# Experts' down product: plain fp32 operands in place of a hi/lo split in three products

### Which function is being tuned?

```python
E, K, D, H, CAP = 64, 2, 512, 256, 1024
scores = sigmoid(xf @ gate_w.T)
top_scores, top_idx = top_k(scores, K)
...
buf = zeros((E, CAP, D)).at[flat_e, pos].set(x_pairs, mode='drop')
h = silu(einsum('ecd,edh->ech', buf, w1)) * einsum('ecd,edh->ech', buf, w3)
y = einsum('ech,ehd->ecd', h, w2)
...
routed = (y_pairs.reshape(-1, K, D) * top_scores[..., None]).sum(axis=1)
shared = silu(xf @ sw1) * (xf @ sw3) @ sw2
out = x + shared + routed
```

### What does the change do?

The down product multiplies the landed fp32 weights `w2_raw` and a plain fp32 copy of the turned h rows, in one product for each of the two blocks of k in place of three. ScalarE copies turned h into the first half of `hid[:, s]` in place of a cast into `ht_hi`; VectorE's low part of h, and both parts of w2, are gone. The down product now waits for the landing of w2 itself, and the w2 load waits for the down product of the tile two back.

```diff
--- before.py
+++ after.py
@@ -246,11 +246,11 @@
         w13_loaded = [sem(f"w13_loaded{s}") for s in range(2)]
         w2_loaded = [sem(f"w2_loaded{s}") for s in range(2)]
         xg_in = [sem(f"xg_in{s}") for s in range(2)]
-        w13h, w13l, w2h, w2l = sem("w13h"), sem("w13l"), sem("w2h"), sem("w2l")
+        w13h, w13l = sem("w13h"), sem("w13l")
         ext_ready, exh_ready, exl_ready, h13_ready, sil_ready, eh_ready = (
             sem("ext_ready"), sem("exh_ready"), sem("exl_ready"), sem("h13_ready"), sem("sil_ready"), sem("eh_ready"))
-        eht_ready, ehth_ready, ehtl_ready, ey_ready, ey_evac = (
-            sem("eht_ready"), sem("ehth_ready"), sem("ehtl_ready"), sem("ey_ready"), sem("ey_evac"))
+        eht_ready, ehth_ready, ey_ready, ey_evac = (
+            sem("eht_ready"), sem("ehth_ready"), sem("ey_ready"), sem("ey_evac"))
         ys_stored = [sem(f"ys_stored{s}") for s in range(2)]
         ys_zeroed = sem("ys_zeroed")
         ystaged, held = sem("ystaged"), sem("held")
@@ -354,7 +354,7 @@
 
             def load2(b, c):
                 s, e = c % 2, expert(b, c)
-                sp.wait_ge(w2l, b + (c + 1))
+                sp.wait_ge(ey_ready, b + (c + 1))
                 sp.dma_start(w2_raw[s], w2[e].rearrange("a (p k) n -> p (a k) n", p=P)).then_inc(w2_loaded[s], 16)
 
             load13(0, 0)
@@ -654,13 +654,12 @@
 
             def down(b, c):
                 s = c % 2
-                pe.wait_ge(ehtl_ready, b + (c + 1))
-                pe.wait_ge(w2l, b + (c + 3))
+                pe.wait_ge(ehth_ready, b + (c + 1))
+                pe.wait_ge(w2_loaded[s], b * 8 + (c - s) * 8 + 16)
                 pe.wait_ge(ey_evac, b + (c + 1))
                 for k in range(KH):
-                    last = mm3(pe, psum[:, 6 + s], ht_hi[:, 2 * s + k, 0:P], ht_lo[:, 2 * s + k, 0:P],
-                               w2_hi[s].rearrange("p (k n) -> p k n", k=KH)[:, k],
-                               w2_lo[s].rearrange("p (k n) -> p k n", k=KH)[:, k], k == 0, k == KH - 1)
+                    last = pe.matmul(psum[:, 6 + s], hid[:, s, P * k:P * (k + 1)], w2_raw[s][:, k],
+                                     start=k == 0, stop=k == KH - 1)
                 last.then_inc(ey_ready, 1)
 
             def step(b, c, x_ahead=True, before=True):
@@ -785,12 +784,6 @@
                 act.wait_ge(h13_ready, b + (c + 1))
                 nc.scalar.copy(w13_hi[s], w_raw[s][:, 0:KD * 2 * H]).then_inc(w13h, 1)
 
-            def split2(b, c):
-                s = c % 2
-                act.wait_ge(w2_loaded[s], b * 8 + (c - s) * 8 + 16)
-                act.wait_ge(ey_ready, b + (c + 1))
-                nc.scalar.copy(w2_hi[s], w_raw[s][:, KD * 2 * H:]).then_inc(w2h, 1)
-
             def x_high(b, c):
                 s = c % 2
                 act.wait_ge(ext_ready, b + (c + 3))
@@ -799,8 +792,7 @@
             def h_high(b, c):
                 s = c % 2
                 act.wait_ge(eht_ready, b + (c + 1))
-                nc.scalar.copy(ht_hi[:, 2 * s:2 * s + 2, 0:P], psum[:, 4 + s, 0:H].rearrange("p (k n) -> p k n", k=KH)
-                               ).then_inc(ehth_ready, 1)
+                nc.scalar.copy(hid[:, s, 0:H], psum[:, 4 + s, 0:H]).then_inc(ehth_ready, 1)
 
             def silu(b, c):
                 s = c % 2
@@ -824,13 +816,10 @@
                 h_high(b, c)
                 if before:
                     store(b, c - 1)
-                if ahead >= 1:
-                    split2(b, c + 1)
 
             act.wait_ge(ys_zeroed, 16 * (2 * YROWS // P // 16))
             split13(0, 0)
             split13(0, 1)
-            split2(0, 0)
             x_high(0, 0)
             step(0, 0, before=False)
             step(0, 1)
@@ -849,7 +838,6 @@
         def _(v):
 
             v.sem_inc(w13l, 2)
-            v.sem_inc(w2l, 2)
 
             def rsqrt(step, o, a, b, width):
 
@@ -1187,24 +1175,12 @@
                 v.tensor_tensor(w13_lo[s], w_raw[s][:, 0:KD * 2 * H], w13_hi[s].bitcast(fp32), ALU.subtract
                                 ).then_inc(w13l, 1)
 
-            def split2(b, c):
-                s = c % 2
-                v.wait_ge(w2h, b + (c + 1))
-                v.tensor_tensor(w2_lo[s], w_raw[s][:, KD * 2 * H:], w2_hi[s].bitcast(fp32), ALU.subtract
-                                ).then_inc(w2l, 1)
-
             def x_low(b, c):
                 s = c % 2
                 v.wait_ge(exh_ready, b + (c + 1))
                 v.tensor_tensor(xt_lo[:, s], psum[:, s].rearrange("p (k n) -> p k n", k=KD),
                                 xt_hi[:, s].bitcast(fp32), ALU.subtract).then_inc(exl_ready, 1)
 
-            def h_low(b, c):
-                s = c % 2
-                v.wait_ge(ehth_ready, b + (c + 1))
-                v.tensor_tensor(ht_lo[:, 2 * s:2 * s + 2, 0:P], psum[:, 4 + s, 0:H].rearrange("p (k n) -> p k n", k=KH),
-                                ht_hi[:, 2 * s:2 * s + 2, 0:P].bitcast(fp32), ALU.subtract).then_inc(ehtl_ready, 1)
-
             def gated(b, c):
                 s = c % 2
                 v.wait_ge(sil_ready, b + (c + 1))
@@ -1214,11 +1190,9 @@
             def step(b, c, ahead=2):
                 if ahead >= 1:
                     x_low(b, c + 1)
-                split2(b, c)
                 gated(b, c)
                 if ahead == 2:
                     split13(b, c + 2)
-                h_low(b, c)
 
             split13(0, 0)
             split13(0, 1)
```

### What did one profiled run look like?

How to read it: one execution, slowest core, us unless ns; L and a number is a source line. 1 busy time by engine, 2 the same in 40 slices (tenths; PEclk the granted TensorE clock), 3 DMA queues, 4 the chain that set the end, 5 groups by cost and what they waited for, 6 DMA issues and landing times. The chain is left out here.

```text
span 1158.4 us, 18488 instructions
## 1 busy us (share of the span) xinstructions
PE 934.4 (81%) x3628; PEld 633.6 (55%) x3630; DVE 837.3 (72%) x1740; ACT 541.5 (47%) x937; POOL 616.4 (53%) x534
## 2 busy tenths in 40 slices
PE   3088888557899899999999983699999998999750
PEld 0054444323566566666556662477777776777640
DVE  7977777536676667776677739788888878888736
ACT  0066667412333323333333212088777777778630
POOL 1477776257765646666666300155555555554630
PEclk7599999768999999999999986599999999999985
DMA  8001000866665645555555402379888988999739
GB/s 326 1 21 29 29 29 29 285 179 182 195 193 157 174 142 154 163 164 167 168 170 173 118 9 91 115 288 331 318 324 317 332 316 320 325 322 331 281 111 373
DMA packets 83657, 224.43 MB, mean 194 GB/s; under 512 B 18384, under 2 KB 27472, under 8 KB 83123
## 3 DMA queue, kind: packets, MB, share of 16 engines
q1 hardware_dynamic: 44466, 131.61, 31.8%
q0 software_dynamic: 34560, 84.20, 24.8%
q10 hardware_dynamic: 4608, 8.39, 2.0%
HBM read 202.38 MB, written 38.52 MB: 208 GB/s over the span
## 5 line engine op out<-in xcount | busy, mean ns | idle before, releaser
L431 POOL DMA_INDIRECT raw<-hw_dram,scan x256 | 266.6, 1041 | 177.4 <-SPq L331 77.5
L752 ACT ACTIVATE gw_hi<-raw,scan x158 | 111.9, 721 | 284.8 <-PE psum L598 213.0
L266 PE MATMUL psum<-sw_hi,xt_hi 128*128 128x512 f32 x448 | 187.2, 418 | 2.1 <-DVE acc L1044 2.1
L267 PE MATMUL psum<-sw_hi,xt_lo 128*128 128x512 f32 x448 | 179.9, 402 | 0.0
L268 PE MATMUL psum<-sw_lo,xt_hi 128*128 128x512 f32 x448 | 179.5, 401 | 0.0
L437 POOL DMA_INDIRECT scratch<-xn_dram,rec x62 | 108.4, 1748 | 112.7 <-DVEq L1179 84.3
L412 POOL DMA_INDIRECT sort_dram<-rec,work x120 | 127.4, 1061 | 74.6 <-issue 39.3
L601 PE MATMUL psum<-raw,row_w 128*128 x316 | 163.9, 601 | 0.0
L1020 DVE SCALAR_TENSOR_TENSOR gw_lo<-raw,scan,gw_hi x158 | 118.5, 750 | 59.2 <-ACT gw_hi L752 45.5
L441 POOL DMA_INDIRECT ys_dram<-scratch,rec x58 | 87.1, 1502 | 125.1 <-ACT scratch L815 116.9
L597 PE MATMUL psum<-gw_hi,row_oh 128*128 x158 | 100.5, 636 | 29.4 <-DVE gw_lo L1020 29.2
(11 more groups left out here) (250 smaller groups left out, 1769.7 us busy)
## 6 DMA issues: line engine op xcount, KB each, us to landing
scan<-in_L_ffn_w_dram SPq DMA_DIRECT2D x96, 512.0 KB, 5.5
work<-in_L_ffn_w_dram SPq DMA_DIRECT2D x96, 512.0 KB, 5.6
ys_dram<-zeros SPq DMA_DIRECT2D x4, 2048.0 KB, 16.2
acc<-in_x_dram SPq DMA_DIRECT2D x1, 4096.0 KB, 15.0
hw_dram<-scratch ACTq DMA_DIRECT2D x16, 256.0 KB, 3.3
raw<-hw_dram,scan POOLq DMA_INDIRECT x256, 3.7
xn_dram<-scratch ACTq DMA_DIRECT2D x16, 256.0 KB, 3.1
raw<-ys_dram SPq DMA_DIRECT2D x8, 512.0 KB, 8.0
```

The source lines that it names most:

```text
L266: pe.matmul(o, a_hi, b_hi, start=first, stop=False)
L267: pe.matmul(o, a_lo, b_hi, start=False, stop=False)
L431: pool.indirect_dma_start(ring[:, PAIR * j + r], None, hw_dram, bass.IndirectOffsetOnAxis(sdst[:, t:t + 1], 0)).then_inc(gathered[j], 16)
L752: nc.scalar.activation(g_hi[:, bass.ds(((q + b) % 2) * 2 + s, 1), :], ring[:, bass.ds((q % QUADS_RING) * QUAD + 2 * s, 1), :], ACT.Copy, s ...
```

### How fast was the old version?

| | before |
|---|---|
| median of 3 runs | 1156.21 us (1152.93 to 1158.37) |
| profiled execution, its own time | 1160.21 us |
| span of the profile | 1158.4 us |
| TensorE busy | 934.4 us (81%) |
| VectorE busy | 837.3 us (72%) |
| ScalarE busy | 541.5 us (47%) |
| DMA in the expert stage (820 to 1060 us) | 323 GB/s |
| mean granted TensorE clock | 0.92 |

### Did it help?

Change in run time: +4.6%.

The kernel got slower: 1210.19 us (median of 4, 1206.61 to 1213.52) against 1154.57 us, a ratio of 1.0455 (95% interval 1.0413 to 1.0498), or 55.6 us more. The prediction had the direction, but said 1177 us and at most 1195 us.

What follows compares the result with a forecast made beforehand. TensorE was almost the bound (5.85 us a step), the late load the likelier limit (18 us over three steps, 6.0 to 6.1 us); 0.15 to 0.4 us over 62 steps, 9 to 25 us less 2, gave 1177 us, range 1161 to 1195.

Steps and rivals of the forecast that it cites:

- the relief of the other engines: Expert stage: VectorE loses 1.21 + 0.42 us and ScalarE 1.06 us a step, shortening waits before h's turn by perhaps 0.2 us.
- this ring: Expert stage: late w2 load delays w1/w3, then splits through down product; about 18 us in three steps, 6.0 to 6.1 us each.
- the time until w1/w3 has landed: Expert stage: w2 and w1/w3 leave as one 1.5 MB burst after each down product, landing about 7 us later at some 340 GB/s.
- the low part of the range: Expert stage: 0.15 us more a step over 62 steps, 9 us before subtracting 2 us; range starts at 1161 us.
- its sum for TensorE: Expert stage: TensorE's busy time, the plain products' extra time and the remaining waits together give 5.85 us a step.
- TensorE's floor: Expert stage: two plain products take 1.72 to 1.90 us against 1.38, so about 5.65 to 5.75 us a step without any wait.

### Why the kernel got slower, and where the prediction went wrong

**The main cause, shown.** In the changed kernel the w2 load may start only after the down product two steps back, and SyncE, which works in order, cannot issue the w1/w3 load behind it until then. w1/w3 land late, and with them come late the split, the gate, the turn of h and the down product that frees the next w2 load: a ring over three steps, which made a step 6.61 us long in place of 5.67. Putting the w1/w3 load ahead of it, with all else of the change kept, brought the time from 1210.19 to 1153.34 us, against 1156.22 us of the kernel before. Four landing buffers for w2, with the order kept, brought it to 1158.75 us. The late release alone, on the old hi/lo product, cost 100 us (1256.86 us, one run; there the split of w2 stops ScalarE too, and the granted clock was 0.94 in place of 1.00). So the plain product, taken together with the relief of the other engines, costs nothing that can be seen here, and the freeing of the load by the product, with the w1/w3 load standing behind it, costs all of the 55.6 us. The Trainium skill, page "DMA: Bandwidth & Descriptors", section "Anatomy of one DMA — SWDGE (gpsimd) path", says that any semaphore wait happens on the issuing sequencer before dispatch; this trace agrees, with the w2 issue at 905.08 us, just behind the down product that ended at 904.9 us, and the w1/w3 issue at 906.31 us.

**Right: the mechanism.** The prediction named this ring (late w2 load, w1/w3 behind it, splits, gate, turn, up, down, over three steps) and called it the likelier limit. The trace of the changed kernel shows it link by link.

**Wrong: the size of one term, the time until w1/w3 has landed.** The prediction gave about 7 us from the release of the loads to the landing of w1/w3, and with it a ring of 18 us, 6.0 to 6.1 us a step. It put the issuing engine's own time between the two loads at nothing. Measured in the changed kernel, in the ring that starts with the w2 issue at 905.08 us, and on average over the 35 rings that start between 820 and 1044 us:

| link | predicted | this ring | average |
|---|---|---|---|
| w2 issue to first w1/w3 issue (905.08 to 906.31) | 0 | 1.23 us | 1.44 us |
| w1/w3 issue to its use by ScalarE (to 913.29) | 7 | 6.98 us | 6.99 us |
| high and low part of w1/w3 (to 917.52) | 4.2 | 4.23 us | 4.23 us |
| x low part, gate, start of the turn (to 918.51) | 1.2 | 0.99 us | 1.01 us |
| turn of h, turn of x, up, down, next w2 issue (to 924.71) | 5.7 | 6.20 us | 6.16 us |
| sum | 18.1 | 19.63 us | 19.82 us |
| a third of it | 6.0 | 6.54 us | 6.61 us |

The average ring accounts for the measured step of 6.61 us in full. The flight of the load was estimated well. What was left out is that SyncE must issue w2, read the next expert number and only then issue w1/w3: 1.23 us in this step, 1.53 us in the next (911.34 to 912.87), where the loop also turns over, and 1.44 us on average. That is 0.48 us a step, most of the 0.58 us by which a step of the ring was taken too short. With the expert numbers read ahead of the wait, this distance was 0.59 us and the kernel 11.0 us faster. A third of the 0.85 us saved, over 62 steps, would be 17 us; the load then took 0.21 us longer and kept part of it. The other 0.15 us a step lie in the last link. Without any wait it takes 5.67 us, as predicted (3.62 us from the turn of h to the down product, 2.05 us from there to the next w2 issue); the rest is waits of TensorE in it, for gathered x rows, and here 0.42 us for ScalarE's copy of h, which stands behind the late high part of w1/w3.

**Wrong as well: the low part of the range.** The prediction let its step range down to 0.15 us more than before, near its sum for TensorE (5.85 us a step), though its own ring gave 6.0 us and more. Where one ring is longer than every other bound, it sets the step, and the smaller bound gives no low end: the kernel ran at the ring's 6.61 us although TensorE was busy for only 68.72 of 80 us. The high end fell short too: 1195 us stands for a step of about 6.3 us.

**Wrong, without effect on the outcome: TensorE's floor.** The prediction added 0.34 to 0.5 us for the plain product to a busy time of 5.27 us a step and called the floor 5.65 to 5.75 us (the sum is 5.61 to 5.77, and 73.73 of 80 us are 5.25 of a step of 5.7 us). With the w1/w3 load ahead of w2 a whole step with the plain product took 5.22 us from down product to down product, and the average step 5.65 us, as before. The busy time of 5.27 us already held parts that are not work, as the record of a turn is longer than the distance to the next start (0.39 us against 0.22 us); the shortest step of the kernel before, from turn of h to turn of h, took 5.08 us. The product itself was priced right: its start lies 1.72 us ahead of the turn of h, four records of 0.43 us. The Trainium skill, page "FP8 and Floating Point Precision", section "TensorE Precision Notes", gives four passes through the array for true fp32; the trace agrees roughly, with 0.86 us for a plain product of 512 columns against 0.23 us for one of the hi/lo products, at a granted clock of 1.00. So three hi/lo products at 0.69 us cost less TensorE time than one plain one, and the 0.34 us a step were taken up by waits that the kernel before had anyway. Between 820 and 1060 us TensorE's waits for VectorE, ahead of the turn of h and for the low part of h, fell from 7.8 and 2.4 us in the kernel before to 0.3 us and nothing in the kernel with w1/w3 ahead of w2; those for gathered x rows grew from 3.7 to 13.6 us.

**What became of the relief.** VectorE lost some 26 us of 80 (64.88 to 38.63) and ScalarE 21 (62.35 to 41.52, part of it only because fewer steps fit). Even with the late load repaired, by issuing w1/w3 ahead of w2, this did not make the kernel measurably faster (a ratio of 0.9983 to the kernel before, 0.9950 to 1.0016). It took away some 10 us of TensorE's waits in 240 us, but the plain product took more of TensorE's time and the waits for gathered rows grew. The DMA engines were at a share of 0.89 before and 0.91 in that kernel. What the relief and the plain product are each worth alone was not measured.

### What carries over to other kernels?

When a change moves the event that frees a buffer, look at what is issued after that load by the same engine, and not only at who uses the buffer: an in-order issuer passes the delay on to loads that were free to go. Sum the ring that this closes, with the issuer's own time between loads in it (register reads and loop turns, here 1.2 to 1.5 us), and divide by the steps that it spans; if that is longer than today's step, expect it as the new step (here 19.82 us in three steps, and 6.61 us a step). A saving in one link can come back in part only, as the others may grow. The remedy is as cheap as the fault: issue the load that can go first, or give the held one more buffers.

### What was not expected of the hardware?

- SyncE's issue between two loads is not free. From the issue of a 0.5 MB load to the next DMA with a register-addressed source lay 1.23 us where a register read stood between them, 1.53 us where the loop also turned over, and 0.59 us with the reads ahead of the wait.
- In the changed kernel a w1/w3 load, issued right behind the w2 load, was used 6.99 us after its issue on average. Each of its halves of 0.5 MB took a median of 5.5 us from issue to landing, against 5.0 us in the kernel before, where the loads lay apart, although the DMA engines were less busy (a share of 0.81 in place of 0.89).
- Two plain fp32 products of 512 columns with 128x128 weights leave four matmul records 0.43 us apart.
